# LoRA B rows gathered raw and split in SBUF, the FFN one chunk behind, contiguous weight pieces

**Profiler page.** The page is one execution under the profiler, slowest core; times in us unless marked ns, Lnnn a source line. Parts: engine busy times, 40 slices in busy tenths (PEclk is TensorE's granted clock), DMA queues, the critical chain, the costliest instruction groups (busy, mean ns, idle before and its releaser), DMA issues.

```text
span 1162.9 us, 25822 instructions
## 1 busy us (share of the span) xinstructions
PE 1077.2 (93%) x9830; PEld 767.0 (66%) x9890; DVE 571.9 (49%) x1244; ACT 387.1 (33%) x559; POOL 117.0 (10%) x100
## 2 busy tenths in 40 slices
PE   6357989999999999999999999999999999999986
PEld 5344847677685867767586776768576676758643
DVE  6343354736354463735445373644547363543554
ACT  4221743323232332423232232423323232322354
POOL 0120101101010110101010110101011010101100
PEclk9678989999999999999999999999999999999998
DMA  8677994324223332411333331232333133232001
GB/s 270 213 221 203 317 294 147 74 61 104 73 61 73 111 73 73 107 60 54 81 102 73 92 91 56 74 75 88 73 92 91 57 93 80 64 73 76 1 37 55
DMA packets 95094, 119.55 MB, mean 103 GB/s; under 512 B 10929, under 2 KB 75698, under 8 KB 95058
## 3 DMA queue, kind: packets, MB, share of 16 engines
q1 hardware_dynamic: 95058, 119.06, 36.6%
HBM read 105.61 MB, written 13.40 MB: 102 GB/s over the span
## 4 chain that ended last, share of the span: by engine, by line
PE 77%; DMA 6%; SPq 6%; DVE 5%; ACT 3%; issue 2%; DVEq 0%; ACTq 0%
PE ps_g L724 7%; PE ps_g L524 6%; PE ps_u L524 6%; PE ps_g L526 6%; PE ps_g L525 6%; PE ps_u L526 6%; PE ps_u L525 6%; PE ps_o L686 6%; PE ps_o L682 6%; PE ps_o L683 6%; PE ps_u L584 4%; PE ps_g L582 3%; DVE x_lo L980 2%; PE ps_u L716 2%; PE ps_u L571 2%
## 5 line engine op out<-in xcount | busy, mean ns | idle before, releaser
L1289 POOL TENSOR_TENSOR act_area<-gact,act_area 128x512 f16<-128x512 f32 x96 | 116.8, 1217 | 972.0 <-DVE act_area L1084 972.0
L524 PE MATMUL ps_g<-x_hi,wg_hi 128*128 128x256 f16 x688 | 190.1, 276 | 20.5 <-DVE wg_lo L980 14.8
L526 PE MATMUL ps_g<-x_hi,wg_lo 128*128 128x256 f16 x688 | 190.0, 276 | 0.0
L524 PE MATMUL ps_u<-x_hi,wu_hi 128*128 128x256 f16 x688 | 189.7, 276 | 0.0
L525 PE MATMUL ps_g<-x_lo,wg_hi 128*128 128x256 f16 x688 | 189.7, 276 | 0.0
L525 PE MATMUL ps_u<-x_lo,wu_hi 128*128 128x256 f16 x688 | 188.8, 274 | 0.0
L526 PE MATMUL ps_u<-x_hi,wu_lo 128*128 128x256 f16 x688 | 188.7, 274 | 0.0
L1081 DVE SCALAR_TENSOR_TENSOR gact<-ps_u,gact 128x512 f32<-128x512 f32 x94 | 60.6, 645 | 237.7 <-ACT gact L857 235.9
L857 ACT ACTIVATE gact<-ps_g 128x512 f32<-128x512 f32 x94 | 52.4, 559 | 299.2 <-PE ps_u L571 297.5
L682 PE MATMUL ps_o<-wd_both,act_area 128*128 128x512 f16 (+1 forms) x352 | 134.7, 383 | 1.0 <-POOL act_area L1289 1.0
L686 PE MATMUL ps_o<-wd_both,act_area 128*128 128x512 f16 (+1 forms) x352 | 134.6, 382 | 0.0
(11 more groups left out here) (160 smaller groups left out, 1842.5 us busy)
## 6 DMA issues: line engine op xcount, KB each, us to landing
b_area<-bgu_scr SPq DMA_DIRECT2D x120, 258.0 KB, 6.3
qhT_area<-in_a_d_all SPq DMA_DIRECT2D x128, 88.0 KB, 1.9
x_stage<-in_xT SPq DMA_DIRECT2D x16, 512.0 KB, 3.8
x_stage<-in_a_gu_all SPq DMA_DIRECT2D x128, 64.0 KB, 1.8
xres<-in_x SPq DMA_DIRECT2D x32, 256.0 KB, 2.7
out<-xres SPq DMA_DIRECT2D x32, 256.0 KB, 2.1
b_d<-bd_scr SPq DMA_DIRECT2D x128, 48.0 KB, 1.7
stage<-in_fgT SPq DMA_DIRECT2D x8, 688.0 KB, 6.4
```

The lines of the kernel that those rows point to most:

```text
L524: pe.matmul(psum_out, l_hi, r_hi, start=first, stop=False)
L526: return pe.matmul(psum_out, l_lo, r_hi, start=False, stop=last)
L1289: nc.gpsimd.tensor_tensor(act_lo[0:M, 2 * p:2 * p + n].rearrange("p a n -> p (a n)"), gact[0:M, p % 2, 0:n].rearrange("p a n -> p (a n)"), ...
```

**Starting point.**

- time, median of 3 runs: 1163.81 us (1162.26 to 1165.21)
- profiled execution's span: 1162.9 us
- TensorE matmul (PE) busy: 1077.2 us, 93%
- VectorE (DVE) busy: 571.9 us, 49%
- ScalarE (ACT) busy: 387.1 us, 33%
- GpSimd (POOL) busy: 117.0 us, 10%
- moved by DMA: 119.55 MB, mean 103 GB/s

**Computes.**

```python
def lora_add(base, inp, A, B):
    Ab = A[layer_idx][lora_indices]
    Bb = B[layer_idx][lora_indices]
    t = jnp.einsum('bri,bni->bnr', Ab, inp)
    return base + jnp.einsum('bor,bnr->bno', Bb, t) * SCALE
gate = lora_add(jnp.einsum('bnh,fh->bnf', x, W_gate), x, A_gate, B_gate)
up = lora_add(jnp.einsum('bnh,fh->bnf', x, W_up), x, A_up, B_up)
act = jax.nn.silu(gate) * up
down = lora_add(jnp.einsum('bnf,hf->bnh', act, W_down), act, A_down, B_down)
...
def activation_quant(x):
    scale = 127.0 / jnp.clip(jnp.max(jnp.abs(x), axis=-1, keepdims=True), EPS)
    return jnp.clip(jnp.round(x * scale), -128.0, 127.0) / scale
def weight_quant(w):
    scale = 1.0 / jnp.clip(jnp.mean(jnp.abs(w)), EPS)
    return jnp.clip(jnp.round(w * scale), -1.0, 1.0) / scale
g = bitlinear(down, w_gate)       # both sides quantized
u = bitlinear(down, w_up)
h = jnp.square(jax.nn.relu(g)) * u
x = x + bitlinear(h, w_down)
```

**Modification.**

- The DRAM tables of LoRA B are gone. Each chunk gathers its experts' raw f32 rows (gate, up and down side by side, 3264 columns, 16 rows of each of 8 batches), ScalarE makes the high half, VectorE the low half, and 12 DMAs spread the halves within SBUF to the places of the products, 12 more for the down part. For the next chunk this split stands behind pair 4.
- The FFN lags one chunk instead of two. q of chunk i-1 is turned after pair 1 of chunk i, and the order of the steps is new. Chunk 0's quantized rows are kept, and its FFN is put at the end, mixed with that of chunk 15.
- Weights and x are laid out on the host so that each loaded piece is contiguous for each partition; the pieces are finer at first, and there are 11 staging slots instead of 4 for the first two rounds.
- The halves of A are stored whole, one behind the other, not interleaved. The ternary weights are made in part beside chunk 2, which waits for them block by block.

```diff
-        STEPS = [("p", 0), ("p", 1), ("f", 0), ("p", 2), ("f", 1), ("p", 3), ("f", 2), ("p", 4), ("f", 3),
-                 ("p", 5), ("f", 4), ("f", 5)]
+        STEPS = [("p", 0), ("p", 1), ("p", 2), ("f", 0), ("p", 3), ("f", 1), ("p", 4), ("f", 2),
+                 ("p", 5), ("f", 3), ("f", 4), ("f", 5)]
...
+        TAIL = [(True, 0), (True, 1), (True, 2), (True, 3)] + [(False, n) for n in range(FSTEPS)]
+        TAIL += [(True, 4), (True, 5)]
+        TAIL_ROWS = [(True, 0), (False, 0), (False, 1), (True, 1)]
...
+        GU_PIECES = [(m, t, 1) for t in (0, 1) for m in "gu"]
+        GU_PIECES += [(m, t, min(2, KF - t)) for t in range(2, KF, 2) for m in "gu"]
+        D_PIECES = [("d", k, min(2, KF - k)) for k in range(0, KF, 2)]
...
+        ROUND_AFTER = [(), (), (), (), (), (0, 1, 2, 3)]
+        ROUND_LATER = [(4, 5, 6, 7), (8, 9, 10), (11, 12, 13)]
+        ROUND_THIRD = [(14, 15), (16, 17), (18, 19), (), (), ()]
...
 # SyncE, loads and stores
-            def store_b(part):
-                f0, f1 = B_PARTS[part]
-                sp.wait_ge(s_llo, 1 + part)
-                for slot, h in ((0, 0), (1, 1), (2, 0)):
-                    for t in range(2):
-                        for_experts = slice(t * P // R, (t + 1) * P // R)
-                        sp.dma_start(bgu_scr[for_experts, slot, :, :, f0:f1],
-                                     b_o[:, h, :, t, f0:f1]).then_inc(s_scrb, 16)
+            def gather_b(expert, arrived=s_braw, c0=0, c1=B_ALL):
+                for b, e in enumerate(expert):
+                    sp.dma_start(b_raw[b * R:(b + 1) * R, c0:c1], b_all[bass.ds(e, 1), :, c0:c1].rearrange(
+                        "e r n -> (e r) n")).then_inc(arrived, 16)
+            def spread_b_gu(arrived=s_bgu, c0=0, c1=B_GU):
+                for g in range(GRP):
+                    for slot, half in ((0, b_hi), (1, b_lo), (2, b_hi)):
+                        sp.dma_start(b_gu[slot * SR:(slot + 1) * SR, g, c0:c1],
+                                     half[g * SR:(g + 1) * SR, c0:c1]).then_inc(arrived, 16)
...
             def body(i, second=False, third=False):
+                held((s_blo, i + 2))
+                gather_b(expert)
...
                 held((s_gu, PAIRS * (i + 1)))
-                gather_b_gu(expert)
+                held((s_blo, i + 3))
+                spread_b_gu()
...
 # TensorE
                     if kind == "p":
                         gate_up_pair(n, bank)
-                        if n == 0 and not second:
-                            turn_q(i - 2, i)
+                        if n == 1:
+                            turn_q(i - 1)
...
                     else:
                         if n == 0:
-                            pe.wait_ge(s_qT, i - 1)
-                            if third:
-                                pe.wait_ge(s_w3, NP)
-                        ffn_block(i - 2, n, bank)
+                            pe.wait_ge(s_qT, i)
+                        if third and n < NBLK:
+                            pe.wait_ge(s_w3, w3_for(n))
+                        ffn_block(n, bank, qT)
...
 # ScalarE
+            def b_hi_next(i):
+                act.wait_ge(s_braw, 16 * CB * (i + 1))
+                act.wait_ge(s_bgu, 16 * GRP * SLOT * i)
+                act.wait_ge(s_bd, 16 * GRP * SLOT * i)
+                nc.scalar.activation(b_hi[:, :], b_raw[:, :], ACT.Copy, scale=B_SCALE).then_inc(s_bhi, 1)
...
                         silu(i, n, bank, fresh=first)
...
+                            if n == 1:
+                                qT_copy(i - 1, qT_kept if second else qT)
+                            if n == 2:
+                                a_d_hi(i)
+                            if n == 3 and not last:
+                                a_gu_hi(i + 1)
+                            if n == 4 and not last:
+                                b_hi_next(i + 1)
+                            if n == 5 and beside:
+                                h_round(TILES * (i - 2), hbuf[:, 0], 0)
...
 # VectorE
+            def b_lo_part(made, c0, c1):
+                dve.wait_ge(s_bhi, made)
+                lo_half(b_lo[:, c0:c1], b_raw[:, c0:c1], B_SCALE, b_hi[:, c0:c1]).then_inc(s_blo, 1)
...
                         act_pair(i, n, bank)
...
+                            if n == 2:
+                                a_d_lo(i)
+                            if n == 3 and not last:
+                                a_gu_lo(i + 1)
+                            if n == 4 and not last:
+                                b_lo_part(i + 3, 0, B_ALL)
+                        if n == 5 and not last:
+                            split_x(i + 1)
...
                     else:
-                        h_block(i - 2, n, bank)
+                        h_block(FSTEPS * (i - 2) + n, n, n % 2, bank, hbuf)
                         if n == NBLK - 1:
-                            h_scale(i - 2, 0)
+                            h_scale(TILES * (i - 2), FSTEPS * (i - 2) + NBLK, hbuf[:, 0], 0)
+                        if n == NBLK:
+                            qh_store(TILES * (i - 2), qh[:, 0], hbuf[:, 0])
```

More of the change, by code:

```diff
@@ L63, in adaln_ffn, with b_col @@
     down_unscale = 1.0 / (ACT_SCALE * W_SCALE)
-    bgu_scr = nc.dram_tensor("bgu_scr", [E, SLOT, R, G2, F], F16).ap()
-    bd_scr = nc.dram_tensor("bd_scr", [E, SLOT, R, H], F16).ap()
+    F0 = B_CUT * P
+    F1 = F - F0
+    B_GU = G2 * F
+    B_ALL = B_GU + H
+    B_RANGES = [(0, G2 * F0), (G2 * F0, B_ALL)]
+    assert CB * R == P and SR == 32
+    def b_col(c, m):
+        return c * F0 + m * P if m < B_CUT else G2 * F0 + c * F1 + (m - B_CUT) * P
     with ExitStack() as ctx:
@@ new lines, in slot_mem, with piece_view @@
+        def slot_mem(j):
+            if j < HERE:
+                return stage[:, j * PIECE:(j + 1) * PIECE]
+            return w3_area[:, (j - HERE) * PIECE:(j - HERE + 1) * PIECE]
+        def piece_view(rnd, n):
+            mat, t, cnt = PIECES[n]
+            mem = slot_mem(slot_of(rnd, n))
+            if mat == "d":
+                return mem[0:P if cnt == 2 else FL, 0:cnt * H]
+            return mem[:, 0:KH * gu_width(t, cnt)]
+        def piece_dram(gT, uT, dT, n):
+            mat, t, cnt = PIECES[n]
+            if mat == "d":
+                if cnt == 1:
+                    return dT[t * P:F, :]
+                return dT[t * P:(t + cnt) * P, :].rearrange("(k p) n -> p k n", p=P)
+            src = gT if mat == "g" else uT
+            return src[:, t * P * KH:t * P * KH + KH * gu_width(t, cnt)]
@@ L297, in adaln_ffn, with piece_for, w3_for @@
+        def piece_for(mat, m):
+            return 1 + next(i for i, (w, t, cnt) in enumerate(PIECES) if w == mat and t <= m < t + cnt)
+        def w3_for(b):
+            return max(piece_for(mat, (BLOCKS[b][1] - 1) // P) for mat in "gu")
+        STEPS = [("p", 0), ("p", 1), ("p", 2), ("f", 0), ("p", 3), ("f", 1), ("p", 4), ("f", 2),
+                 ("p", 5), ("f", 3), ("f", 4), ("f", 5)]
         assert PAIRS == 6 and FSTEPS == 6
@@ L331, in _, with load_piece @@
         def _(sp):
-            b_in, bd = lora_in_views()
-            b_o, bd_o = lora_out_views()
+            cond = (wgT, wuT, wdT)
+            ffn = (fgT, fuT, fdT)
             def load_x(i):
-                sp.dma_start(x_stage[:, :, :], xT.rearrange("(k p) (c n) -> c p k n", p=P, n=CH)[
-                    bass.ds(i, 1)].rearrange("a p k n -> (a p) k n")).then_inc(s_x, 16)
-            def load_piece(mats, rnd, n):
+                sp.dma_start(x_stage[:, :, :].rearrange("p k n -> p (k n)"),
+                             xc[bass.ds(i, 1)].rearrange("a p n -> (a p) n")).then_inc(s_x, 16)
+            def load_piece(rnd, n):
                 m = rnd * NP + n
[L341 to L345, removed]
+                j = slot_of(rnd, n)
+                if rnd == 2:
+                    if n < HERE:
+                        before = (s_abs, NP - (SLOTS - j) % SLOTS)
+                        last = max(k for k in range(2 * NP) if k % SLOTS == j)
+                        before = (s_abs, last - NP + 1)
+                    else:
+                        before = (s_w3, n - HERE + 1)
+                    sp.wait_ge(*before)
+                elif m >= SLOTS:
+                    old = m - SLOTS
+                    sp.wait_ge(*((s_free, old + 1) if old < NP else (s_abs, old - NP + 1)))
+                sp.dma_start(piece_view(rnd, n) if PIECES[n][0] != "d" or PIECES[n][2] == 1 else
+                             piece_view(rnd, n).rearrange("p (k n) -> p k n", n=H),
+                             piece_dram(*(cond if rnd == 0 else ffn), n)).then_inc(s_stage[j], 16)
             def experts(i):
@@ L431, in _ @@
-            gather_b_gu(expert, *B_PARTS[1], arrived=s_bgu_rest)
+            gather_b(expert, s_braw, *B_RANGES[1])
+            load_piece(0, 8)
+            load_piece(0, 9)
+            sp.wait_ge(s_blo, 1)
+            spread_b_gu(s_bgu_first, *B_RANGES[0])
+            for n in range(10, NGU):
+                load_piece(0, n)
```

(228 more changed lines are left out.)

750 lines of the change are left out of this document (321 added, 429 removed).

**Effect.** New time over old: 1.1435, so slower.

The changed kernel takes 1330.11 us (median of 4; 1328.58 to 1334.83) against 1163.92 us: a ratio of 1.1435, 95% interval 1.1409 to 1.1461. It is slower by 166 us.

A forecast was written before the change was run, and what follows sets the result against it. The prediction took TensorE to bound the kernel from chunk 3 on. From 1163.8 us it took 36 for the start and 6 for the end, added 77 for B's split: 1199, taken as 1197 us, range 1158 to 1222.

The forecast's parts named there:

- the raw rows' gather: Loading LoRA B's raw rows in each chunk: the forecast's sum has no term for it.
- the start's waits: Chunks 0 and 1: 20 to 25 us of waits allowed, beside 10 us for the first data.
- TensorE bounds the steady part: From chunk 3 on TensorE bounds the kernel, 590.44 of 600 us busy, 67.3 us per chunk.
- The split of B behind pair 4: Between pair 4 and FFN block 2, waits cost 5.9 us per chunk over 13 chunks: plus 77 us.
- The start gives 36 us: Without table stores and with contiguous loads, chunk 2 starts near 135 us instead of 171: minus 36.
- The end gives 6 us: At the end, more independent work stands beside the serial steps: minus 6 us.
- The strongest way to the other side: Queues overlap better, a chunk loses only 2 us, the start gains 45: 1139 us; chance of faster 0.17.

The follow-up runs named there:

- both narrow: Changed kernel with, from chunk 1 on, 64 of the 3264 columns of B gathered and 64 split, spreads whole: 1189.88 us.

**Why the prediction was wrong.**

The prediction said slower, 1197 us, in a range of 1158 to 1222; the kernel takes 1330.1 us, 166 us more than before. The direction was right; the size was short by 133 us. The main cause of the outcome is the raw LoRA B rows in two roles: eight gathers of 204 KB per chunk that each write 16 neighbouring partitions and hold the DMA queue for about 15 us (1.67 MB at 110 GB/s), and the split of 3264 columns that stands between two read-outs. With 64 columns gathered and split instead of 3264, a steady chunk takes 68.2 us instead of 76.8 (67.1 before), and the kernel 1189.9 us: 139 of the 164 us by which the span grew are gone.

By stretches, the forecast missed 58 us in the steady chunks (77 forecast, 135.3 measured), 69 us in the start, up to the end of chunk 1 (36 saved forecast, 32.7 lost measured), and 2 us at the end. Two terms failed: the raw rows' gather, put at nothing, and the start's waits.

- **TensorE bounds the steady part, so a delay of its steps adds up: right.** It was busy 590.44 of 600 us before and 529.84 after, and the 14 chunks from chunk 2 on give 135.3 us of the 164.4 us that the span grew by.
- **The split of B behind pair 4 costs 5.9 us a chunk, 77 in all: mechanism right, size somewhat high.** ScalarE's part took 2.9 us and VectorE's 3.6 us (3.2 and 3.8 expected). With the gather spread over all partitions but the split whole, a chunk took 72.4 us and TensorE waited up to 3.4 us for a block behind the split (4 forecast); with both narrow, 68.2. So the split costs 4.2 us a chunk, some 59 in all, where the gather is fast. Beside the slow gather, making the split narrow saved only 2.1 us a chunk (76.8 to 74.7).
- **The gather had no price: the step that failed.** The prediction counted what engines do with the rows and not how they arrive. With the split narrow and the gather whole a chunk took 74.7 us, with both narrow 68.2: the gather costs 6.5 us a chunk by itself (split and gather together 8.6, since they overlap in part). In a steady chunk the DMA engines were 0.98 busy at 110 GB/s, LoRA A's 64 KB behind the raw rows landed after 9.9 us instead of 1.8, ScalarE stood 10 us ahead of A's high half, and the read-out of FFN block 1 stood behind it. Spreading the same bytes over all 128 partitions brought a gather from 8 to 3.3 us and the kernel to 1254.3 us; placing the same 16 rows on every eighth partition brought 4.3 us and 1266.1 us. That is not a matter of which of the two goes first: with A's rows issued first the wait went from A to the raw rows, and a chunk took 76.6 us. A gather issued much earlier in the chunk was not tried. The Trainium skill (SBUF — State Buffer, section Door 1: the DMA port swizzle) says that partitions 0 to 15 reach 4 of the 16 ports that DMA has to SBUF, and gives 104 GB/s for them in a 1 MiB transfer; the trace, at 110 GB/s, agrees. By the same section's port formula every eighth partition reaches 8 ports; that run's faster landing agrees in direction.
- **The start gives 36 us: failed, it costs 32.7.** The prediction counted 102 us of work in chunks 0 and 1, 10 us for the first data and 20 to 25 us of waits. No row shows the 102 us (51 a chunk); with both narrow TensorE was busy 55.8 us in chunk 1, at a clock of 0.87. Three waits alone come to 61 us. The finer contiguous pieces did their part: TensorE was through with the pairs of chunk 0 near 58 us, against 75.4 before. Then it waited 35.4 us for the low half of chunk 1's x, since SyncE issued, one by one, 12 spreads of B's down rows (0.5 to 0.6 us each), the register loads of the experts' indices, the raw rows and A's rows, and x only when A's rows had left the staging area. That took back the lead and 5.1 us more. The other 27.6 us were lost in chunk 1: 12.6 us of wait for the sum of the weights' magnitudes, which stood behind A's late rows (1.7 us with B narrow, 2.7 before), and 13.0 us for the LoRA A product of chunk 2, which VectorE makes behind ternary rounding that waits for an FFN piece (13.6 us with B narrow). So with B narrow 20.7 us of the 32.7 are gone, chunk 0 ends 1.6 us earlier than before, and the 12.0 us left lie in chunk 1, beside that wait of 13.6 us; no run took it away. With A and x of chunk 1 issued earlier in addition the start gained only 5.1 us, since the spreads then became what the split of B waited for.
- **The end gives 6 us: nearly right.** It gave 3.6 us.
- **The new order of the steps had no price.** About 1.1 us a chunk is left with both narrow, beside waits of up to 1.2 us for an FFN block; 14 chunks make 15 us. That the order makes them is argued; no run put the old order back.
- **The clock.** No price was given to it. In the idle 6 us of a chunk the granted clock was 0.74 and in the 6 us of work right behind them 0.69, each part at 1.2 and part at 2.4 GHz, and it was 0.95 on average from 400 to 1000 us against 1.00 before; it is 0.99 with the rows on all partitions and 1.00 with both narrow. The 6.5 and 4.2 us above include it. The Trainium skill (TensorE: Matmul & The Clock Gate, section Part 1: The HAM clock gate) describes a gate that sets this clock by how busy TensorE has recently been; the order of idle time and fall in this trace agrees.

The strongest way to the other side was a start that gains 45 us and chunks that lose only 2. The start lost 32.7 us and a chunk lost 9.7.

**What to carry to other kernels.**

Price a load by the partitions it lands on as well as by its bytes, and then ask what stands behind it in the same queue: here 1.67 MB a chunk moved at 110 GB/s and made a 64 KB load late (9.9 us instead of 1.8) on which every later read-out then waited. When an operation that waits for a load is placed between two read-outs of a tight rotation, its wait becomes that of the rotation. A start that reaches one point 17 us sooner gains nothing until the next thing in program order has its inputs too, so follow the sum to the next stage's first product.

**What the runs showed of the hardware.**

- Gathers of 16 rows of 13 KB from DRAM: on 16 neighbouring partitions 7.7 us from issue to landing (400 to 1000 us), on every eighth partition 4.3 us, as 128 pieces on all partitions 3.3 us, with the same queue and eight in a row each time. The eight on different groups of 16 partitions did not add up: from 624 to 631 us, with the last of them and A's rows in the queue, 110 GB/s were moved at a DMA share of 0.98.
- The spreads within SBUF, 32 neighbouring partitions and 172 KB each, landed in 3.6 to 3.7 us; with all 24 of a chunk in place and B's gather and split narrow, a steady chunk took 68.2 us.
- SyncE issues about one transfer in 0.5 to 0.6 us. The steady chunk of the changed kernel issues 53 of them, with a pause of 6 us (610.2 to 616.2 us) in which the register loads of the experts' indices stand, so the time at which a load can start is a matter of its place in that queue.
